# One AdaLN transformer block on one core: GpSimd's indirect transfers one tile at a time, gates two slots behind their turn

## The chip, the cores and the metric

The kernel runs on one core of a Trainium2 chip. The metric is the device time of one execution in microseconds; lower is better. A core has five engines with queues of their own: TensorE (PE, matrix products; "PEld" is its weight load), VectorE (DVE), ScalarE (ACT), GpSimd (POOL) and SyncE (SP, which issues most DMAs). Engines wait for one another through semaphores, and a DMA adds 16 to a semaphore once it has landed.

## The reference

One block with adaptive layer norm over `x` of 2 batches x 1024 tokens x 256 features, in float32:

```python
sa, ca, ga, sb, cb, gb = (silu(c) @ wmod) split in six          # ga, gb kept away from zero
h = layernorm(x) * (1 + ca) + sa
x = x + ga * attention(h)           # 16 query heads on 4 key heads, head size 128, causal softmax
h = layernorm(x) * (1 + cb) + sb
# mixture of 8 experts, 2 per token
logits = h @ gate_w.T
top_vals, top_idx = top_k(logits, 2)
w = softmax(top_vals)
y = sum_f w[f] * (h @ expert_w[top_idx[f]].T + expert_b[top_idx[f]])
x = x + gb * y
```

## The kernel before

The 2048 tokens are 16 tiles of 128: tiles 0 to 7 are batch 0, 8 to 15 batch 1. The first 800 us are attention, 32 heads one after another, TensorE busy throughout. The change lies behind it, in the expert stage. Every engine has its instructions in a fixed order, written out by hand in loops over "slots" `s`, and semaphores alone set when each may start. All products with weights are three products of halves (`hi`, `lo`).

There are three ways for a token tile to go through the experts.

*Batch 0, "slots" 0 to 22.* During attention the rows of batch 0 were scattered to DRAM, sorted by expert, into 23 slots of 128 rows. For slot `s` PE turns the rows (`turn_slot`, L1144, two slots ahead), ACT cuts the upper half (`slot_upper`, L1413), DVE the lower one (`slot_lower`, L2086), PE multiplies with the one expert (`slot_product`, L1309 and L944 to L948), ACT copies the result out (`slot_finish`, L1588), SP stores it to DRAM (L556). Later GpSimd gathers for each of the 8 tiles both chosen results of every token by two indirect DMAs (`gather`, j = 0 to 7, L884), ACT weighs the first (`weigh_first`, L1645), DVE adds the second and the residual (`join`, L2315 to L2323), SP stores the output (L565).

*Near tiles (batch 1, the first four).* Beside the slots of batch 0 they are normalised, turned (`late_step` u = 0 to 3, L1330), copied (`late_copy`, L1596) and gated (`gate`, L1342). From the logits DVE chooses the two experts (`best_two`, `best_index`, `weights_of`), counts tokens per expert (`near_counts`), PE sums the counts (`rank_again`, L1351), ACT reads them (L1624), DVE turns them into row numbers (`near_places`, parts 0 to 2; the last instruction, L2261, writes `n_place_u`). Then GpSimd scatters the four tiles to DRAM by two indirect DMAs each (`scatter_again`, L867), SP loads the 15 new slots in three DMAs (L560, `slots1_in`), and they run as slots 23 to 37. Their gathers are j = 8 to 11 (L888).

*Far tiles (batch 1, the last four, d = 0 to 3).* They go through all eight experts (`experts`, L1369), weighed by `coef` and summed on ACT and DVE (`mix_first`, `mix`, L2304). They are turned and gated too (`late_step` and `gate`, u = 4 to 7); their copies from PSUM are on ACT (`late_copy`, L1600, two activations each).

PE's order is: slots 0 to 22 with the turns and gates between them, d = 0, d = 1, slots 23 to 37, d = 2, d = 3. The joins of tiles 1 to 5 stand between slots 23 to 37 on ACT and DVE at the places that `JOIN_AT` gives; tiles 6 to 9 stand inside d = 2 and d = 3, and 10 and 11 at the very end. An engine that waits for a gather at such a place holds back what stands behind it.

GpSimd's order at the end is: 4 x 2 scatters, 8 x 2 gathers of batch 0 (the first waits until slots 0 to 22 are stored), 4 x 2 gathers of the near tiles (the first waits until slots 23 to 37 are stored), then the last sums of far tile 2 (`finish(2)`, L897 to L901). Before the change the scatters don't wait for each other, and gather j waits for gather j - 3:

```python
if j >= GATHERS:                                                    # GATHERS = 3
    pool.wait_ge(gathered[j % GATHERS], 32 * (j // GATHERS))
```

Of the kernel before, what the change touches and what calls it, by code (L numbers as in the profile page):

```python
# [30 lines left out]
ALU = mybir.AluOpType  # L31
# [32 lines left out]
GATHERS = 3  # L64
JOIN_AT = {2: 1, 4: 2, 7: 3, 9: 4, 12: 5}

# [78 lines left out]
def adaln_block(nc, x, wq, bq, wkv, bkv, wo, gate_w, expert_w, expert_b, c_in, wmod, out):  # L145
    ctx = ExitStack()
    with ctx:
# [449 lines left out]
        def _(pool):  # L597
# [327 lines left out]
        def _(pe):  # L925
# [391 lines left out]
            def late_step(u):  # L1317

                if u == 0:
                    pe.wait_ge(o_lo_set, NC * B * HEADS)  # L1320
                else:
                    pe.wait_ge(late_read, u)
                if u < HALF:
                    pe.wait_ge(row1_set, u + 1)
                    src = x_rows1[:, u, :]
                else:
                    pe.wait_ge(xn2_set, u - HALF + 1)
                    src = xn2[:, u - HALF, :]
                for k in range(KE):
                    last = pe.transpose(ps_o[:, k * P:(k + 1) * P], src[:, k * P:(k + 1) * P], ident[:, :])  # L1330
                last.then_inc(late_turn, 1)

            def gate(u):

                pe.wait_ge(late_read, u + 1)
                if u == 0:
                    pe.wait_ge(y_add, 4 * B * HEADS)
                if u == HALF:
                    pe.wait_ge(rank_set, 1)
                for k in range(KE):  # L1340
                    src = row_t1[:, u % 2, k, :] if u < HALF else h2[:, u - HALF, k, :]
                    last = pe.matmul(ps_m[:, (u % HALF) * EXPERTS:(u % HALF + 1) * EXPERTS], src, gate_t[:, k, :],  # L1342
                                     start=k == 0, stop=k == KE - 1)
                last.then_inc(gate_mm, 1)
# [11 lines left out]
            def experts(d, e2):  # L1356

                if e2 == 0:
                    pe.wait_ge(h2_hi_set, d + 1)
                if d == 0:  # L1360
                    if e2 == 2:
                        pe.wait_ge(slot_out, SLOTS)
# [15 lines left out]
            for q in range(NS - LAG, NS):  # L1378
                weigh_values(n, G - 1, q, False)
            turn_after = {2: 0, 4: 1, 6: 2, 8: 3, 12: 4, 13: 5, 14: 6, 15: 7}  # L1380
            gate_after = {3: (0,), 5: (1,), 7: (2,), 9: (3,), 15: (4,), 16: (5, 6), 17: (7,)}
            for s in range(SLOTS):
                if s + 2 < SLOTS:
                    turn_slot(s + 2)
                slot_product(s, first_e[s])
                if s < 2:
                    pe.wait_ge(y_add, n * 4 + 2 + s)
                    project(n, 1, 1, s)
                for u in gate_after.get(s, ()):
                    gate(u)  # L1390
# [20 lines left out]
        def _(act):  # L1411
# [178 lines left out]
            def late_copy(u):  # L1590

                act.wait_ge(late_turn, u + 1)
                if u < HALF:
                    if u >= 2:
                        act.wait_ge(gate_mm, u - 1)
                    nc.scalar.activation(row_t1[:, u % 2, :, :].rearrange("p k t -> p (k t)"), ps_o[:, 0:KE * P],  # L1596
                                         ACT.Copy).then_inc(late_read, 1)
                else:
                    for k in range(KE):
                        last = nc.scalar.activation(h2[:, u - HALF, k, :], ps_o[:, k * P:(k + 1) * P], ACT.Identity,  # L1600
                                                    scale=modt[:, MOD_CB, k, 1:2], bias=modt[:, MOD_SB, k, 1:2])
                    last.then_inc(late_read, 1)

# [7 lines left out]
            def read_logits(c, count):  # L1611
                act.wait_ge(gate_mm, count)
                nc.scalar.activation(c["logits"][:, :, :].rearrange("p n e -> p (n e)"), ps_m[:, 0:HALF * EXPERTS],
                                     ACT.Copy).then_inc(c["logits_set"], 1)

# [69 lines left out]
            for s in range(SLOTS):  # L1685
                if s + 2 < SLOTS:
                    slot_upper(s + 2)
                if s > 0:
                    slot_finish(s - 1)
                if s in (3, 5, 7, 9):  # L1690
                    late_copy((s - 3) // 2)
                if s == 10:
                    read_logits(near, HALF)
                if s == 12:
# [5 lines left out]
                if s in (17, 18):  # L1700
                    hidden2_hi(s - 17)
                if s == 18:
                    read_logits(late, 2 * HALF)
# [3 lines left out]
            for d in range(HALF):  # L1707
                if d == 2:
# [23 lines left out]
        def _(dve):  # L1732
# [453 lines left out]

            def weights_of(c):

                done = 2 * HALF + 1
                dve.wait_ge(c["egap_set"], 1)  # L2190
                nc.vector.tensor_scalar(c["wsum"][:, :], c["egap"][:, :], 1.0, None, ALU.add).then_inc(c["step"], 1)
                dve.wait_ge(c["step"], done)
                for f in range(FREE):
                    nc.vector.tensor_tensor(c["pick"][:, f, :, :], tiles4(iota8[:, :]),
                                            c["first"][:, :, f:f + 1].to_broadcast([P, HALF, EXPERTS]),
                                            ALU.is_equal).then_inc(c["step"], 1)
                dve.wait_ge(c["step"], done + 1)
                nc.vector.reciprocal(c["weight"][:, 0, :], c["wsum"][:, :]).then_inc(c["step"], 1)
                dve.wait_ge(c["step"], done + 4)
                nc.vector.tensor_tensor(c["weight"][:, 1, :], c["egap"][:, :], c["weight"][:, 0, :],  # L2200
                                        ALU.mult).then_inc(c["step"], 1)

            def near_counts():

                c, done = near, 2 * HALF + 6
                nc.vector.tensor_tensor(n_both[:, :, :], c["pick"][:, 0, :, :], c["pick"][:, 1, :, :],
# [56 lines left out]
            def coefficients():  # L2263
# [29 lines left out]
            def mix(d, joins):  # L2293

                par = d % 2
                for e in range(2, EXPERTS):
# [9 lines left out]
                    if e in joins:  # L2306
                        join(joins[e])

            def join(j):
# [19 lines left out]
            for s in range(SLOTS):  # L2329
                if s + 2 < SLOTS:  # L2330
                    slot_lower(s + 2)
                if s < 2:
                    add_projection(n, 1, B - 1, 1, s)
                    near_scale(s)
                    statistics(2 + s)
                if s in (2, 3):
                    near_scale(s)
                if 4 <= s < 8:
                    statistics(s)
                if s == 10:  # L2340
                    best_two(near)
                if s == 11:
                    best_index(near)
                if s == 12:
                    weights_of(near)
                if s == 13:
                    near_counts()
                if s in (15, 16, 17):
                    near_places(s - 15)
                if s in (18, 19):  # L2350
                    hidden2_lo(s - 18)
                if s == 20:
                    best_two(late)
                if s == 21:
                    best_index(late)
                if s == 22:
                    weights_of(late)
                    coefficients()
            for d in range(HALF):
# [9 lines left out]
                if d == 1:  # L2369
                    slot_lower(SLOTS)  # L2370
                    slot_lower(SLOTS + 1)
                    finish(1)
# [31 lines left out]
```

## Time and profile before

| | before |
|---|---|
| time, median of 3 runs (lowest to highest) | 902.33 us (901.48 to 905.05) |
| the profiled execution's own time | 901.97 us |
| its span, first to last instruction | 900.0 us |
| busy in the span: PE / DVE / ACT / POOL | 96% / 82% / 60% / 36% |
| mean granted TensorE clock | 0.995 of full speed |

The profile is of one execution. A row of its timeline gives the start in us, the length, the engine, the line of the kernel, the operation, output and input, how often, and in brackets how long the engine was idle before and what ended that. "To landing" of a DMA runs from the start of its issue to the moment its semaphore is complete.

### The profile page before, as it was taken

The numbers are of one execution on the slowest core, as the hardware profiler recorded it, in microseconds if no ns is written. First come the engines' busy times: TensorE is split into PE (matmuls) and PEld (weight loads), VectorE is DVE, ScalarE is ACT, GpSimd is POOL, SyncE is SP. The second block draws the span as 40 slices with busy tenths as digits, with TensorE's granted clock in tenths as the row PEclk, the third lists the DMA queues.
The fourth block names the chain that finished last, engine by engine and source line by source line (L and its number), as shares of the span: only waits on it lengthen the run. The fifth ranks groups of instructions, "written<-read, shape, count | busy, mean of one in ns | idle before, by whom it ended". The sixth has DMA issues, their size and how long they took to land.

```text
span 900.0 us, 16981 instructions
## 1 busy us (share of the span) xinstructions
PE 867.8 (96%) x5399; PEld 771.1 (86%) x5399; DVE 742.0 (82%) x1680; ACT 543.7 (60%) x1255; POOL 325.7 (36%) x398
## 2 busy tenths in 40 slices
PE   5999999999999999999999999999999999999985
PEld 5678888888888888888888888888898888888884
DVE  6777888888888888878878888888889898886576
ACT  4487666666666666664666666666666566655452
POOL 3464122222222222140534444444422225566554
PEclk9999999999999999999999999999999999999998
DMA  7000620000000000300000000000000001442473
GB/s 246 7 12 13 228 66 13 12 12 12 12 12 12 12 12 12 107 7 7 6 18 13 13 12 13 13 12 14 12 13 13 13 13 42 135 153 83 149 250 112
DMA packets 36649, 43.08 MB, mean 48 GB/s; under 512 B 3060, under 2 KB 33814, under 8 KB 36502
## 3 DMA queue, kind: packets, MB, share of 16 engines
q1 hardware_dynamic: 34216, 35.94, 12.4%
q0 software_dynamic: 2304, 6.29, 2.2%
q8 instruction: 36, 0.59, 0.3%
q14 instruction: 29, 0.24, 0.1%
q10 hardware_dynamic: 64, 0.02, 0.0%
HBM read 32.02 MB, written 15.20 MB: 52 GB/s over the span
## 4 chain that ended last, share of the span: by engine, by line
PE 91%; DVE 5%; ACT 2%; issue 1%; DMA 1%; SPq 0%; DVEq 0%; ACTq 0%
PE ps_t L1055 13%; PE ps_s L944 9%; PE ps_s L948 9%; PE ps_s L945 9%; PE ps_o L936 7%; PE ps_o L940 7%; PE ps_o L937 7%; PE ps_m L944 3%; PE ps_m L948 3%; PE ps_m L945 3%; PE ps_m L936 3%; PE ps_m L940 3%; PE ps_m L937 3%; PE ps_o L1065 1%; PE ps_t L1144 1%
## 5 line engine op out<-in xcount | busy, mean ns | idle before, releaser
L1413 ACT ACTIVATE pt_hi<-ps_t 128x512 fp32r<-128x512 f32 (+2 forms) x320 | 170.9, 534 | 124.5 <-PE ps_t L1055 124.0
L1463 ACT ACTIVATE probs<-ps_s,neg_max 128x128 f32<-128x128 f32 (+7 forms) x256 | 189.9, 742 | 79.6 <-DVE neg_max L1854 77.0
L1863 DVE TENSOR_TENSOR pt_lo<-ps_t,pt_hi 128x512 fp32r<-128x512 f32 (+2 forms) x320 | 192.2, 601 | 13.0 <-ACT pt_hi L1413 9.0
L1854 DVE TENSOR_REDUCE neg_max<-ps_s 128x1 f32<-128x128 f32 (+7 forms) x256 | 192.3, 751 | 3.7
L695 POOL TENSOR_TENSOR q_lo<-raw,q_hi 128x512 fp32r<-128x512 f32 x60 | 77.4, 1290 | 311.5 <-ACT q_hi L1413 311.5
L1055 PE MATMUL ps_t<-ident,probs 128*128 128x128 f32 x1152 | 188.6, 272 | 0.9 <-DVE pt_lo L1863 0.9
L1055 PEld LDWEIGHTS ps_t<-ident,probs 128*128 128x128 f32 x1152 | 141.8, 141 | 20.5 <-DVE pt_lo L1863 4.9
L944 PE MATMUL ps_s<-k_hi,q_hi 128*128 128x512 f32 (+2 forms) x354 | 148.4, 419 | 2.4 <-ACT probs L1463 2.4
L1901 DVE SCALAR_TENSOR_TENSOR acc<-ps_m,rsum,acc 128x256 f32<-128x256 f32 x256 | 111.3, 476 | 16.7 <-PE ps_m L948 16.1
L948 PE MATMUL ps_s<-k_hi,q_lo 128*128 128x512 f32 (+2 forms) x354 | 123.3, 348 | 0.0
L945 PE MATMUL ps_s<-k_lo,q_hi 128*128 128x512 f32 (+2 forms) x354 | 122.5, 346 | 0.0
L1848 DVE TENSOR_TENSOR ps_s<-ps_s,mask 128x128 f32<-128x128 f32 x256 | 75.4, 295 | 56.9 <-PE ps_s L948 49.5
L936 PE MATMUL ps_o<-pt_hi,v_hi 128*128 128x512 f32 (+2 forms) x320 | 119.6, 374 | 0.7 <-DVE o_lo L1868 0.7
L940 PE MATMUL ps_o<-pt_lo,v_hi 128*128 128x512 f32 (+2 forms) x320 | 115.5, 361 | 0.0
L937 PE MATMUL ps_o<-pt_hi,v_lo 128*128 128x512 f32 (+2 forms) x320 | 115.1, 360 | 0.0
L944 PEld LDWEIGHTS ps_s<-k_hi,q_hi 128*128 128x128 f32 x354 | 66.9, 189 | 8.1 <-issue 2.4
L944 PE MATMUL ps_m<-wo_hi,o_hi 128*128 128x256 f32 x256 | 72.8, 284 | 0.1
L948 PE MATMUL ps_m<-wo_hi,o_lo 128*128 128x256 f32 x256 | 72.4, 283 | 0.0
L948 PEld LDWEIGHTS ps_s<-k_hi,q_lo 128*128 128x128 f32 x354 | 66.4, 188 | 6.8
L945 PE MATMUL ps_m<-wo_lo,o_hi 128*128 128x256 f32 x256 | 72.1, 282 | 0.0
L945 PEld LDWEIGHTS ps_s<-k_lo,q_hi 128*128 128x128 f32 x354 | 67.7, 191 | 2.0
L940 PEld LDWEIGHTS ps_o<-pt_lo,v_hi 128*128 128x128 f32 x320 | 60.1, 188 | 8.3
(305 smaller groups left out, 1718.6 us busy)
## 6 DMA issues: line engine op xcount, KB each, us to landing
slot_out_dram<-y_slot SPq DMA_DIRECT2D x38, 128.0 KB
wq_raw<-in_L_attn_wq_dram SPq DMA_DIRECT2D x32, 128.0 KB, 2.3
wo_raw<-in_L_attn_wo_dram SPq DMA_DIRECT2D x32, 128.0 KB, 2.0
wkv_raw<-in_L_attn_wkv_dram SPq DMA_DIRECT2D x2, 1024.0 KB, 6.5
acc<-in_L_attn_x_dram SPq DMA_DIRECT2D x2, 1024.0 KB, 15.8
we_raw<-in_L_ffn_expert_w_dram SPq DMA_DIRECT2D x1, 2048.0 KB, 8.3
slot_rows<-slot_rows_dram SPq DMA_DIRECT2D x2, 1024.0 KB, 8.1
slot_rows_dram<-in_L_attn_x_dram SPq DMA_DIRECT2D x1, 1920.0 KB, 16.7
```

The lines of the kernel that those rows point to most:

```text
L936: nc.tensor.matmul(out_ap, a[0], b[0], start=start, stop=False)
L937: nc.tensor.matmul(out_ap, a[1], b[0], start=False, stop=False)
L940: return nc.tensor.matmul(out_ap, a[0], b[1], start=False, stop=stop)
L944: nc.tensor.matmul(out_ap, a[0], b[0], start=start, stop=False)
L945: nc.tensor.matmul(out_ap, a[0], b[1], start=False, stop=False)
L948: return nc.tensor.matmul(out_ap, a[1], b[0], start=False, stop=stop)
L1055: last = pe.transpose(ps_t[:, q % 2, col:col + P], probs[par][:, p0:p0 + P], ident[:, :])
L1413: return nc.scalar.activation(dst, src, ACT.Copy, scale=scale)
L1463: nc.scalar.activation(probs[par][:, prob_offset(i):prob_offset(i) + w], ps_s[:, i % 2, col:col + w], ACT.Exp, bias=neg_max[:, par, i:i + ...
L1854: nc.vector.tensor_reduce(neg_max[:, par, i:i + 1], ps_s[:, i % 2, col:col + w], AXIS_X, ALU.max, negate=True).then_inc(max_set, 1)
L1863: nc.vector.tensor_tensor(pt_lo[:, q % PT, lo:CH], ps_t[:, q % 2, lo:CH], pt_hi[:, q % PT, lo:CH].bitcast(F32), ALU.subtract).then_inc(pt_ ...
L1901: last = nc.vector.scalar_tensor_tensor(row, ps_m[:, i * E:(i + 1) * E], rsum[:, par, tile:tile + 1], row, ALU.mult, ALU.add)
```

## The change

Three things are changed together.

1. *Indirect transfers.* `scatter_again(m)` for m of 1 and more waits until both scatters of tile m - 1 have landed. `gather(j)` for j of 1 and more waits until both of gather j - 1 have landed. Loads, sizes and number of the DMAs are as before.
2. *Gates.* `gate(u)` now stands two slots behind `late_step(u)` (one before for some, and with the copy in between on a full ACT), and turns use two PSUM banks in alternation (`turn_bank`). The far gates have a bank of their own (`gate_bank`), so they no longer wait until the counts are read (`rank_set`).
3. *Copies.* The four copies of far tiles go from ACT (`late_copy`, two activations) to DVE (`hidden2`, two `tensor_scalar`). `weights_of` is split so that the counts come first, `rank_again` and `near_places` are moved forward, the projections of the last head, `JOIN_AT`, and the cutting of slots 23 and 24 are put elsewhere.

```diff
-JOIN_AT = {2: 1, 4: 2, 7: 3, 9: 4, 12: 5}
+JOIN_AT = {1: 1, 3: 2, 6: 3, 9: 4, 12: 5}
+        def turn_bank(u):
+            return ps_o if u % 2 == 0 else kv_bank(2)
+        def gate_bank(u):
+            return ps_m if u < HALF else kv_bank(3)
...
@@ scatter_again(m), GpSimd
                 if m == 0:
                     pool.wait_ge(n_place_set, 1)
                     pool.wait_ge(row1_set, HALF)
+                else:
+                    pool.wait_ge(scattered1, 16 * FREE * m)
@@ gather(j), GpSimd
-                if j >= GATHERS:
-                    pool.wait_ge(gathered[j % GATHERS], 32 * (j // GATHERS))
+                if j >= 1:
+                    pool.wait_ge(gathered[(j - 1) % GATHERS], 32 * ((j - 1) // GATHERS + 1))
@@ late_step(u), TensorE
                 if u == 0:
                     pe.wait_ge(o_lo_set, NC * B * HEADS)
-                else:
-                    pe.wait_ge(late_read, u)
+                elif u == HALF:
+                    pe.wait_ge(late_read, HALF)
+                elif u >= 2:
+                    pe.wait_ge(late_read, u - 1)
@@ gate(u), TensorE
-                if u == HALF:
-                    pe.wait_ge(rank_set, 1)
@@ TensorE, slots 0 to 22
-            turn_after = {2: 0, 4: 1, 6: 2, 8: 3, 12: 4, 13: 5, 14: 6, 15: 7}
-            gate_after = {3: (0,), 5: (1,), 7: (2,), 9: (3,), 15: (4,), 16: (5, 6), 17: (7,)}
+            turn_after = {2: 0, 3: 1, 5: 2, 7: 3, 10: 4, 12: 5, 14: 6, 16: 7}
+            gate_after = {4: 0, 5: 1, 7: 2, 9: 3, 12: 4, 14: 5, 16: 6, 18: 7}
...
-                if s < 2:
-                    pe.wait_ge(y_add, n * 4 + 2 + s)
-                    project(n, 1, 1, s)
+                if s in (0, 2):
+                    pe.wait_ge(y_add, n * 4 + 2 + s // 2)
+                    project(n, 1, 1, s // 2)
...
-                if s == 14:
+                if s == 13:
                     rank_again()
@@ ScalarE, slots 0 to 22
-                if s in (13, 14, 15, 16):
-                    late_copy(s - 9)
-                if s == 15:
+                if s == 14:
                     read_rank()
@@ ScalarE, d = 1
+                if d == 1:
+                    slot_upper(SLOTS)
+                    slot_upper(SLOTS + 1)
                 if d + 2 < HALF:
                     hidden2_hi(d + 2)
                 if d == 1:
-                    slot_upper(SLOTS)
-                    slot_upper(SLOTS + 1)
                     weigh_first(0)
@@ VectorE, a new function
+            def hidden2(d):
+                dve.wait_ge(late_turn, HALF + d + 1)
+                for k in range(KE):
+                    last = nc.vector.tensor_scalar(h2[:, d, k, :], turn_bank(d)[:, k * P:(k + 1) * P],
+                                                   modt[:, MOD_CB, k, 1:2], modt[:, MOD_SB, k, 1:2], ALU.mult, ALU.add)
+                last.then_inc(late_read, 1)
@@ VectorE, mix(d) and slots 0 to 22
+                    if d == 1 and e in (5, 6):
+                        slot_lower(SLOTS + e - 5)
...
+                if s in (11, 13, 15, 17):
+                    hidden2((s - 11) // 2)
                 if s == 12:
-                    weights_of(near)
-                if s == 13:
+                    picks_of(near)
                     near_counts()
-                if s in (15, 16, 17):
-                    near_places(s - 15)
+                if s == 14:
+                    weights_of(near, 2 * HALF + 3 + HALF)
+                    near_places(0)
+                if s == 15:
+                    near_places(1)
+                    near_places(2)
```

How GpSimd's queue stands at the passage from scatters to gathers, first before the change. The names are those of the code; the semaphores that an instruction waits for are in brackets:

```order
L867 DMA slot_rows_dram<-x_rows_153,n_place_u 1920x256 [waits row1_set,n_place_set]
L867 DMA slot_rows_dram<-x_rows_153,n_place_u 1920x256 x7
L884 DMA picked<-slot_out_dram,r_place_u 128x256 [waits y_stored2,y_stored3,y_stored1,y_stored0]
L884 DMA picked<-slot_out_dram,r_place_u 128x256 x5
L884 DMA picked<-slot_out_dram,r_place_u 128x256 [waits gathered0]
```

The same passage on GpSimd after the change, from the last tile's scatters on:

```order
L877 DMA slot_rows_dram<-x_rows_153,n_place_u 1920x256 [waits scattered1]
L877 DMA slot_rows_dram<-x_rows_153,n_place_u 1920x256
L894 DMA picked<-slot_out_dram,r_place_u 128x256 [waits y_stored2,y_stored3,y_stored1,y_stored0]
L894 DMA picked<-slot_out_dram,r_place_u 128x256
L894 DMA picked<-slot_out_dram,r_place_u 128x256 [waits gathered0]
```

The eight scatters were one run and the first six gathers another; now every second DMA stands behind a wait for the pair ahead of it.

The second place is on VectorE, where the row numbers of the near tiles are finished, before the change (`slot_lo` is the lower half of a slot two ahead, `n_place_u` the row numbers that the scatters need):

```order
L2236 TENSOR_REDUCE n_end<-n_order 128x8
L2086 TENSOR_TENSOR slot_lo_170<-ps_t,slot_hi_167 128x256
L2239 TENSOR_TENSOR n_base<-n_end,n_used 128x8
L2240 TENSOR_TENSOR n_slot_cube<-slot_iota,n_end 128x105
L2245 SCALAR_TENSOR_TENSOR n_rank<-n_base,n_rank 128x32
L2248 TENSOR_REDUCE n_expert<-n_slot_cube 128x15
L2086 TENSOR_TENSOR slot_lo_171<-ps_t,slot_hi_168 128x256
L2252 TENSOR_TENSOR near_pick<-near_pick,n_rank 128x32 x2
L2255 CAST n_expert_u<-n_expert 128x15
L2258 TENSOR_REDUCE n_place<-near_pick 128x4 x2
L2261 CAST n_place_u<-n_place 128x8
```

The same place on VectorE after the change (`h_209` is the far tile's copy that was on ScalarE):

```order
L2244 TENSOR_REDUCE n_end<-n_order 128x8
L2091 TENSOR_TENSOR slot_lo_172<-ps_t,slot_hi_169 128x256
L2286 TENSOR_SCALAR h_209<-ps_o,modt 128x128 x2
L2247 TENSOR_TENSOR n_base<-n_end,n_used 128x8
L2248 TENSOR_TENSOR n_slot_cube<-slot_iota,n_end 128x105
L2253 SCALAR_TENSOR_TENSOR n_rank<-n_base,n_rank 128x32
L2256 TENSOR_REDUCE n_expert<-n_slot_cube 128x15
L2260 TENSOR_TENSOR near_pick<-near_pick,n_rank 128x32 x2
L2263 CAST n_expert_u<-n_expert 128x15
L2266 TENSOR_REDUCE n_place<-near_pick 128x4 x2
L2269 CAST n_place_u<-n_place 128x8
```

One slot's lower half fewer stands between the counts and the row numbers (slot 17 now, slots 17 and 18 were there), and one far tile's copy has come in.

## Rows read from the trace of the kernel before

**Rows 1.** Timeline of VectorE, the end: the last join.

```profile
895.88 0.48 DVE L2315 SCALAR_TENSOR_TENSOR both_parts<-picked,near_weight,first_part 128x256 f32<-128x256 f32 x1
...
896.92 0.42 DVE L2323 TENSOR_TENSOR joined<-both_parts,acc 128x256 f32<-128x256 f32 x1
```

**Rows 2.** Timeline of SyncE: the load of slots 23 to 37, the last store.

```profile
850.53 1.49 SPq L560 DMA_DIRECT2D slot_rows<-slot_rows_dram  x3
...
897.74 0.43 SPq L570 DMA_DIRECT2D out_dram<-y_out  x1
```

**Rows 3.** Timeline of ScalarE: the weighing of the last gather.

```profile
892.04 0.51 ACT L1645 ACTIVATE first_part<-picked,near_weight 128x256 f32<-128x256 f32 x1 [1.95 <-DMA picked<-slot_out_dram,n_place_u]
```

**Rows 4.** Timeline of GpSimd from the first scatter to the last gather.

```profile
839.11 1.12 POOL L867 DMA_INDIRECT slot_rows_dram<-x_rows,n_place_u  x1 [14.29 <-DVE n_place_u L2261]
...
848.12 0.96 POOL L867 DMA_INDIRECT slot_rows_dram<-x_rows,n_place_u  x1 [0.30 <-issue]
849.52 0.99 POOL L884 DMA_INDIRECT picked<-slot_out_dram,r_place_u  x1 [0.44 <-issue]
...
852.07 0.95 POOL L884 DMA_INDIRECT picked<-slot_out_dram,r_place_u  x1 [0.31 <-issue]
853.32 0.95 POOL L884 DMA_INDIRECT picked<-slot_out_dram,r_place_u  x1 [0.30 <-issue]
...
859.90 1.09 POOL L884 DMA_INDIRECT picked<-slot_out_dram,r_place_u  x1 [0.65 <-DMA picked<-slot_out_dram,r_place_u]
...
869.10 0.94 POOL L884 DMA_INDIRECT picked<-slot_out_dram,r_place_u  x1 [0.30 <-issue]
880.24 0.94 POOL L888 DMA_INDIRECT picked<-slot_out_dram,n_place_u  x1 [10.20 <-DMA slot_out_dram<-y_slot]
...
889.24 0.94 POOL L888 DMA_INDIRECT picked<-slot_out_dram,n_place_u  x1 [0.30 <-issue]
```

**Rows 5.** Line L867, the eight scatters: time from issue to landing.

```profile
DMA to landing us min/median/max: 2.4/2.5/3.5
```

**Rows 6.** Line L884, the sixteen gathers of batch 0: time to landing.

```profile
DMA to landing us min/median/max: 3.1/4.4/6.7
```

**Rows 7.** Line L888, the eight near gathers: time to landing.

```profile
DMA to landing us min/median/max: 2.8/2.8/2.8
```

**Rows 8.** DMA issues from 853.2 to 853.4 us, last column us to landing.

```profile
picked<-slot_out_dram,r_place_u POOLq DMA_INDIRECT x1, 6.3
```

**Rows 9.** DMA issues from 859.8 to 861.4 us, median us to landing.

```profile
picked<-slot_out_dram,r_place_u POOLq DMA_INDIRECT x2, 3.2
```

**Rows 10.** Waits of TensorE, 806 to 845 us: total, times, longest.

```profile
PE ps_o L1330 <- ACT h L1600: 1.2, 2, 0.6
PE ps_m L1342 <- ACT n_rank L1624: 0.8, 1, 0.8
PE ps_m L1342 <- ACT row_t L1596: 0.8, 4, 0.2
```

**Rows 11.** Two stretches: busy us of PE, PEld, DVE, ACT, POOL; granted clock, DMA.

```profile
835.00:841.00 6.00, 6.00 (x42) 6.00 (x41) 2.64 (x14) 3.34 (x11) 1.59 (x2) 0.72 0.17 59
877.00:890.00 13.00, 12.97 (x59) 10.42 (x57) 8.05 (x21) 4.18 (x10) 7.63 (x8) 1.00 0.40 121
```

**Rows 12.** Timeline of VectorE: counts and row numbers of the near tiles.

```profile
829.08 0.57 DVE L2213 TENSOR_TENSOR n_before<-n_before,n_both 128x8 f32<-128x8 f32 x3
...
834.77 0.22 DVE L2236 TENSOR_REDUCE n_end<-n_order 128x8 f32<-128x64 f32 x1
...
835.96 0.16 DVE L2239 TENSOR_TENSOR n_base<-n_end,n_used 128x8 f32<-128x8 f32 x1
...
838.65 0.17 DVE L2261 CAST n_place_u<-n_place 128x8 uint32<-128x8 f32 x1
```

**Rows 13.** Timeline of ScalarE: the summed counts of the near tiles are read.

```profile
833.73 0.22 ACT L1624 ACTIVATE n_rank<-ps_m 128x40 f32<-128x40 f32 x1
```

**Rows 14.** The page's costly groups: VectorE on a 128x128 tile in PSUM.

```profile
L1848 DVE TENSOR_TENSOR ps_s<-ps_s,mask 128x128 f32<-128x128 f32 x256 | 75.4, 295 | 56.9 <-PE ps_s L948 49.5
```

More of the change, by code:

```diff
@@ L1329, in late_step @@
                 for k in range(KE):
-                    last = pe.transpose(ps_o[:, k * P:(k + 1) * P], src[:, k * P:(k + 1) * P], ident[:, :])
+                    last = pe.transpose(turn_bank(u)[:, k * P:(k + 1) * P], src[:, k * P:(k + 1) * P], ident[:, :])
                 last.then_inc(late_turn, 1)
@@ L1337, in gate @@
                     pe.wait_ge(y_add, 4 * B * HEADS)
-                if u == HALF:
-                    pe.wait_ge(rank_set, 1)
                 for k in range(KE):
                     src = row_t1[:, u % 2, k, :] if u < HALF else h2[:, u - HALF, k, :]
-                    last = pe.matmul(ps_m[:, (u % HALF) * EXPERTS:(u % HALF + 1) * EXPERTS], src, gate_t[:, k, :],
+                    last = pe.matmul(gate_bank(u)[:, (u % HALF) * EXPERTS:(u % HALF + 1) * EXPERTS], src, gate_t[:, k, :],
                                      start=k == 0, stop=k == KE - 1)
@@ L1360, in experts @@
                 if d == 0:
+                    if e2 == 1:
+                        pe.wait_ge(late["logits_set"], 1)
                     if e2 == 2:
@@ L1385, in _ @@
                 slot_product(s, first_e[s])
-                if s < 2:
-                    pe.wait_ge(y_add, n * 4 + 2 + s)
-                    project(n, 1, 1, s)
-                for u in gate_after.get(s, ()):
-                    gate(u)
+                if s in (0, 2):
+                    pe.wait_ge(y_add, n * 4 + 2 + s // 2)
+                    project(n, 1, 1, s // 2)
+                if s in gate_after:
+                    gate(gate_after[s])
                 if s in turn_after:
                     late_step(turn_after[s])
-                if s == 14:
+                if s == 13:
                     rank_again()
@@ L1592, in late_copy @@
                 act.wait_ge(late_turn, u + 1)
[L1593 to L1602, printed above, removed]
+                if u >= 2:
+                    act.wait_ge(gate_mm, u - 1)
+                nc.scalar.activation(row_t1[:, u % 2, :, :].rearrange("p k t -> p (k t)"), turn_bank(u)[:, 0:KE * P],
+                                     ACT.Copy).then_inc(late_read, 1)
             def hidden2_hi(d):
@@ L1612, in read_logits @@
                 act.wait_ge(gate_mm, count)
-                nc.scalar.activation(c["logits"][:, :, :].rearrange("p n e -> p (n e)"), ps_m[:, 0:HALF * EXPERTS],
-                                     ACT.Copy).then_inc(c["logits_set"], 1)
+                nc.scalar.activation(c["logits"][:, :, :].rearrange("p n e -> p (n e)"),
+                                     gate_bank(count - 1)[:, 0:HALF * EXPERTS], ACT.Copy).then_inc(c["logits_set"], 1)
             def gap_exponential(c):
@@ L1689, in _ @@
                     slot_finish(s - 1)
[L1690 to L1691 removed]
+                if s in (3, 4, 6, 8):
+                    late_copy((3, 4, 6, 8).index(s))
                 if s == 10:
                     read_logits(near, HALF)
[L1694 removed]
+                if s == 13:
                     gap_exponential(near)
[L1696 to L1698 removed]
+                if s == 14:
                     read_rank()
[L1700 to L1702 removed]
+                if s in (16, 17):
+                    hidden2_hi(s - 16)
+                if s == 19:
                     read_logits(late, 2 * HALF)
@@ L2185, in best_index, with picks_of @@
                 nc.vector.tensor_copy(c["first"][:, :, :], c["index"][:, :, 0:FREE]).then_inc(c["step"], 1)
[L2187 to L2192, printed above, removed]
+            def picks_of(c):
+                dve.wait_ge(c["step"], 2 * HALF + 1)
                 for f in range(FREE):
@@ L2196, in weights_of @@
                                             ALU.is_equal).then_inc(c["step"], 1)
+            def weights_of(c, done):
+                dve.wait_ge(c["egap_set"], 1)
+                nc.vector.tensor_scalar(c["wsum"][:, :], c["egap"][:, :], 1.0, None, ALU.add).then_inc(c["step"], 1)
                 dve.wait_ge(c["step"], done + 1)
                 nc.vector.reciprocal(c["weight"][:, 0, :], c["wsum"][:, :]).then_inc(c["step"], 1)
-                dve.wait_ge(c["step"], done + 4)
+                dve.wait_ge(c["step"], done + 2)
                 nc.vector.tensor_tensor(c["weight"][:, 1, :], c["egap"][:, :], c["weight"][:, 0, :],
@@ L2203, in near_counts @@
             def near_counts():
-                c, done = near, 2 * HALF + 6
+                c, done = near, 2 * HALF + 3
+                dve.wait_ge(c["step"], done)
                 nc.vector.tensor_tensor(n_both[:, :, :], c["pick"][:, 0, :, :], c["pick"][:, 1, :, :],
@@ L2331, in _ @@
                     slot_lower(s + 2)
[L2332 to L2337, printed above, removed]
+                if s == 0:
+                    near_scale(0)
+                    statistics(2)
+                    near_scale(1)
+                    add_projection(n, 1, B - 1, 1, 0)
+                if s == 1:
+                    statistics(3)
+                if s == 2:
+                    add_projection(n, 1, B - 1, 1, 1)
+                    near_scale(2)
+                if s == 3:
+                    near_scale(3)
                 if 4 <= s < 8:
                     statistics(s)
-                if s == 10:
+                if s == 11:
                     best_two(near)
-                if s == 11:
                     best_index(near)
+                if s in (11, 13, 15, 17):
+                    hidden2((s - 11) // 2)
                 if s == 12:
-                    weights_of(near)
-                if s == 13:
+                    picks_of(near)
                     near_counts()
-                if s in (15, 16, 17):
-                    near_places(s - 15)
+                if s == 14:
[4 more added lines that the diff above has]
+                    near_places(2)
                 if s in (18, 19):
@@ L2353, in _ @@
                     best_two(late)
+                    best_index(late)
                 if s == 21:
-                    best_index(late)
+                    picks_of(late)
                 if s == 22:
-                    weights_of(late)
+                    weights_of(late, 2 * HALF + 3)
                     coefficients()
@@ L2369, in _ @@
                 if d == 1:
-                    slot_lower(SLOTS)
-                    slot_lower(SLOTS + 1)
                     finish(1)
```

## The prediction

> **What bounds the kernel now.** I read the end first and went back. The last join ends at 897.34 us (896.92 + 0.42) and the span at 900.0, after the last store at 897.74 [rows 1, 2]. So from the last join's end to the span's end it is 2.66 us. That join's first half is the last gather's: it is issued at 889.24, lands 2.8 us later, and ScalarE, which sat idle 1.95 us for it, starts at 892.04 [rows 3, 4, 7]. So GpSimd's queue of indirect transfers already ends on the path at the very end. From the landing to the last join's end 5.3 us pass, of which only about 2.0 are needed: 0.51 for the weighing [rows 3] and 1.46 from the start of `both_parts` to the end of `joined` [rows 1]. The rest is VectorE's backlog.
>
> Then I followed that queue back. Its 16 gathers of batch 0 run from 849.52 to 869.10; then GpSimd sits idle for 10.20 us until slots 23 to 37 are stored, and starts the near gathers at 880.24 [rows 4]. Before that the eight scatters run from 839.11 to 848.12, and they wait 14.29 us for the row numbers `n_place_u`. The reader is to see two things here. The issues follow each other every 1.25 to 1.29 us ((848.12 - 839.11) / 7 = 1.29; 853.32 - 852.07 = 1.25), while one takes 2.4 to 6.7 us to land [rows 5 to 7]. So two to five are under way at once, and the rate is that of the issue, not of the landing. And the queue has 10.2 us of slack, no more.
>
> **The change part by part.**
>
> *The waits between tiles.* After the change a pair costs one spacing, the landing of its second half, and the wake of GpSimd: 1.25 + L + w, in place of 2.5. For w, one gather issued at 853.32 landed 6.3 us later, at 859.62, and GpSimd went on at 859.90 [rows 4, 8]: w = 0.28. For L the rows bound it. Scatters: 2.4 to 3.5, median 2.5. Gathers of batch 0: 3.1 to 6.7, median 4.4; these numbers hold with up to three tiles in the queue, so one alone may be quicker, and 2.8 (near gathers, all eight alike) is the lowest that any gather shows. I take 2.5 for scatters, which is their median; 4.4 for the first two gather pairs, which run beside the load of slots 23 to 37, as those did that took 6.3; 3.2 for the other six, as the two at 859.90 and after show [rows 9]; and 2.8 for the near ones. The periods are 1.29 + 2.5 + 0.28 = 4.07 (scatters), 5.93, 4.73 and 4.33 us.
>
> *When the chain starts.* In the trace the counts of the near tiles end at 829.65, are read back at 833.73, `n_end` ends at 834.99, and the row numbers at 838.82 [rows 12, 13]. The reading came late because `rank_again` stood behind slot 14 and two far turns that waited 0.6 us each for ScalarE's copies, and `read_rank` behind another copy [rows 10]. Now it stands right behind slot 13: 4.1 us become some 1.5. From `n_end` on, 3.8 us hold two slots' lower halves and their waits; now one slot's half (0.4), a far copy and the nine small instructions (estimated at 0.16 apiece from the lengths in rows 12, 1.4 us) follow without a gap: 2.4. The counts themselves come about 1 us earlier: four gates lose 0.2 us of waiting each [rows 10], and they stand a slot ahead, against one far copy that comes in. Sum: 2.6 + 1.4 + 1 = 5.0, so row numbers at 833.8 (832.8 to 836). A far copy on VectorE is not in the trace; the nearest row is 0.295 us for 128x128 in PSUM [rows 14], so two make 0.6 a tile. On ScalarE they go, and nothing waits for ScalarE there any more.
>
> *The sum along GpSimd.* First scatter 833.8 + 0.29 = 834.1 (the trace has 0.29 from 838.82 to 839.11). The fourth pair starts three periods later, at 846.3, its second half at 847.6, and the first gather 1.40 after that, at 849.0 (as 848.12 to 849.52). The trace has 849.52. So what the earlier row numbers win, the three waits between scatters spend. The load of the new slots, too, starts at 847.6 + 2.5 = 850.1 in place of 850.53 [rows 2], and no slot stage can begin much sooner. Then two gather pairs at 5.93 give 860.9, six at 4.73 give 889.3. There the near gathers start, 9 us later than before: the 10.2 us of slack are used up, and the slots' stores, which set 880.24 before, no longer decide. Three periods of 4.33 give 902.3, and the last landing is at 902.3 + 1.25 + 2.8 = 906.3, where the trace has 892.04. VectorE has no backlog by then, since its other sums of far tiles were done while it waited, so 2.0 to the last join's end and 2.66 to the span's end remain: 911.0. GpSimd's `finish(2)` is queued behind the last gather, but its store is the last in SyncE's order in either kernel. The profiled execution took 901.97 against a span of 900.0, so 1.97 lie around it: 913. (That execution lies 0.36 below the median of the runs, 902.33, which I leave out of the sum.)
>
> *What TensorE gains and why it doesn't show.* Its waits for copies and counts (1.2 + 0.8 + 0.8 us, rows 10) go, and most of what a stretch of 6 us right behind them lost at a granted clock of 0.72, between the lower (1.2 GHz) and the upper (2.4 GHz) of its two levels [rows 11]. I count 4 us for slots 0 to 22. But d = 1 then meets the load of slots 23 to 37, which is not earlier, and between those slots stand the weighings of tiles 1 to 5, whose gathers now come every 4.7 to 5.9 us. ScalarE waits at each, and the cuts and copies of the following slots are queued behind it, so TensorE is held to that pace. Cutting slots 23 and 24 earlier, the new `JOIN_AT` and the projections save TensorE waits at places that are then set by gathers; I cost them at nothing. Without that cover they would be a gain of 1 to 3 us.
>
> *A rule weighed.* The landing of a pair is now paid at each of eleven more places, and the rows say 2.8 at least for a gather. The Trainium skill (DMA: Bandwidth & Descriptors, section Anatomy of one DMA — SWDGE (gpsimd) path) gives a transfer from GpSimd as 2.0 us plus its bytes over 436e3 per us, most of it the confirmation of the last write; for 128 KB that is 2.3 us, an estimate from that page. The scatters' 2.4 agrees; the gathers' 2.8 to 6.7 does not, and the sum goes by the rows.
>
> **The rivals.**
>
> A. *Alone in the queue, gathers land as fast as scatters.* If the 3.1 to 6.7 us are only queueing behind the neighbours, and one tile alone lands in the 2.4 us of the fastest scatter, the period is 1.25 + 2.4 + 0.28 = 3.93. Then 849.0 + 8 x 3.93 = 880.4, just where the slots' stores were, three more and 3.65 to the last landing: 895.9, span 900.5, time 902.5, no change. It decides from a mean L of about 2.7 downwards. For it: the load on the queue falls. Against: the near gathers show 2.8 eight times, with little else under way. Chance 0.08. The 2.3 us of the Trainium skill's page (DMA: Bandwidth & Descriptors, same section) would bring this case about.
>
> B. *The clock goes with the stalls.* The stretch at 0.72 followed stalls of 0.6 to 0.8 us [rows 11]. The gather waits stall TensorE about 1 to 2 us, five times. If it came out of them at its lower level, 1.2 GHz, and stayed there for d = 2 and d = 3, these would take 26 us in place of 13 [rows 11]. Slots 23 to 37 end about 2.5 us after gather 5 lands (849.0 + 11.86 + 3 x 4.73 + 1.25 + 3.2 = 879.5), at 882, so TensorE ends at 908; two mixes, three sums and two joins at about 1.5 us each and the store bring 916, time 918. Against: in the second stretch the clock is 1.00 throughout. Chance 0.11.
>
> C. *The waits cost less than they look, and the slot stage decides.* If the row numbers came earlier still and the last half landed before its neighbour's issue was done, only the 4 us of TensorE would show: 898. No row has a landing below 2.4 us. Chance 0.03.
>
> **How the numbers follow.** My forecast, the queue of GpSimd as worked out, has 0.78. About 0.5% is what a measurement of this kernel can tell from no change, so slower begins at 906.8. The floor of my case, 2.8 for every gather and the row numbers 1 us sooner, gives 906.3; I put 0.05 of the 0.78 there. So slower has 0.73 + 0.11 (B) = 0.84; same 0.05 + 0.07 of A = 0.12; faster 0.01 of A + 0.03 (C) = 0.04. The range: from 905, below my floor, to 921. For the upper end, L = 4.4 for all gathers of batch 0 adds 6 x 1.2 = 7.2, which gives 920; the first two pairs at 6.3 would add 3.8 alone. A and C are left outside.
>
> **What would show it.** In the profile of the changed kernel: row numbers near 834; scatter pairs every 4.1 us, the last landing near 850; gather pairs at 4.5 to 6 us, each ended by the DMA ahead of it; the near gathers starting near 889 behind gather 7 and not behind the slots' stores; ScalarE waiting for gathers between slots 23 and 37; the last landing near 906 and the last join 2 us behind it. It is wrong if gathers land in under 2.7 us, if GpSimd still idles for the stores at the near gathers, or if TensorE ends the chain.

## The result, and the profile after

| | before | after |
|---|---|---|
| time, median | 903.01 us (8 runs) | 916.87 us (7 runs, 915.19 to 917.68) |
| ratio after / before | | 1.0151, 95% interval 1.0134 to 1.0168 |
| the profiled execution's own time, its span | 901.97, 900.0 us | 916.65, 914.7 us |

The changed kernel is 1.5% slower. The forecast was 913, with 905 to 921 as the range. Besides the seven runs there are the profiled execution and one more of 920.40; with both the median is the same.

GpSimd's timeline in the changed kernel shows where the time is. It answers to [rows 4] of before.

```profile
835.16 1.12 POOL L877 DMA_INDIRECT slot_rows_dram<-x_rows,n_place_u  x1 [9.90 <-DVE n_place_u L2269]
836.58 0.96 POOL L877 DMA_INDIRECT slot_rows_dram<-x_rows,n_place_u  x1 [0.30 <-issue]
839.25 0.96 POOL L877 DMA_INDIRECT slot_rows_dram<-x_rows,n_place_u  x1 [1.70 <-DMA slot_rows_dram<-x_rows,n_place_u]
...
844.28 0.96 POOL L877 DMA_INDIRECT slot_rows_dram<-x_rows,n_place_u  x1 [2.81 <-DMA slot_rows_dram<-x_rows,n_place_u]
...
850.78 0.99 POOL L894 DMA_INDIRECT picked<-slot_out_dram,r_place_u  x1 [0.30 <-issue]
852.08 0.95 POOL L894 DMA_INDIRECT picked<-slot_out_dram,r_place_u  x1 [0.30 <-issue]
858.36 0.94 POOL L894 DMA_INDIRECT picked<-slot_out_dram,r_place_u  x1 [5.33 <-DMA picked<-slot_out_dram,r_place_u]
...
862.54 0.98 POOL L894 DMA_INDIRECT picked<-slot_out_dram,r_place_u  x1 [1.99 <-DMA picked<-slot_out_dram,r_place_u]
...
867.33 0.95 POOL L894 DMA_INDIRECT picked<-slot_out_dram,r_place_u  x1 [2.50 <-DMA picked<-slot_out_dram,r_place_u]
...
892.42 1.10 POOL L898 DMA_INDIRECT picked<-slot_out_dram,n_place_u  x1 [2.65 <-DMA picked<-slot_out_dram,r_place_u]
...
907.10 0.95 POOL L898 DMA_INDIRECT picked<-slot_out_dram,n_place_u  x1 [0.30 <-issue]
```

Every second issue, but for the first scatter and the first gather, now follows a stretch of idle time that a DMA ended. The near gathers start at 892.42 behind a gather of batch 0, no longer behind the slots' stores.

The chain of work that ended last, followed back from the end, runs along this queue. Its pieces give start, length and what it was; "issue" after a DMA is the time from the landing to the next issue:

```profile
852.08 6.02 DMA picked<-slot_out_dram,r_place_u
858.10 0.26 issue
858.36 0.94 POOL picked L894
859.30 0.30 issue
859.61 2.68 DMA picked<-slot_out_dram,r_place_u
...
907.10 2.91 DMA picked<-slot_out_dram,n_place_u
910.04 0.52 ACT first_part L1651
```

The same queue's waits in total, from 800 us on (total, times, longest):

```profile
POOL picked L894 <- DMA picked<-slot_out_dram,r_place_u: 21.3, 7, 5.3
...
POOL picked L898 <- DMA picked<-slot_out_dram,n_place_u: 6.7, 3, 2.3
POOL slot_rows_dram L877 <- DMA slot_rows_dram<-x_rows,n_place_u: 6.2, 3, 2.8
...
POOL picked L898 <- DMA picked<-slot_out_dram,r_place_u: 2.7, 1, 2.7
```

The span's 14.7 us can be laid out stage by stage on this queue, from its starts here and in [rows 4]:

| stage | before | after | difference |
|---|---|---|---|
| first scatter | 839.11 | 835.16 | -3.95 |
| first scatter to first gather | 10.41 | 15.62 | +5.2 |
| first gather to first near gather | 30.72 | 41.64 | +10.9 |
| first near gather to last landing | 11.80 | 17.62 | +5.8 |
| last landing to the span's end | 7.96 | 4.66 | -3.3 |

The last landing is read from ScalarE, which goes on at 910.04 as it did at 892.04 in [rows 3]. The three rows are ScalarE's weighing, VectorE's last operation and SyncE's last store of the changed kernel; they answer to [rows 1 to 3]:

```profile
910.04 0.51 ACT L1651 ACTIVATE first_part<-picked,near_weight 128x256 f32<-128x256 f32 x1 [3.91 <-DMA picked<-slot_out_dram,n_place_u]
```
```profile
911.63 0.43 DVE L2341 TENSOR_TENSOR joined<-both_parts,acc 128x256 f32<-128x256 f32 x1
```
```profile
912.46 0.43 SPq L578 DMA_DIRECT2D out_dram<-y_out  x1
```

VectorE's last join ends 2.0 us behind the landing: the backlog of before is gone, and that gives 3.3 us back.

What the rearrangement was to do, it does. These are VectorE's row numbers and ScalarE's reading of the counts in the changed kernel, against [rows 12, 13]:

```profile
828.80 0.57 DVE L2221 TENSOR_TENSOR n_before<-n_before,n_both 128x8 f32<-128x8 f32 x3
...
832.47 0.22 DVE L2244 TENSOR_REDUCE n_end<-n_order 128x8 f32<-128x64 f32 x1
...
832.93 0.72 DVE L2286 TENSOR_SCALAR h<-ps_o,modt 128x128 f32<-128x128 f32 x2
...
834.70 0.17 DVE L2269 CAST n_place_u<-n_place 128x8 uint32<-128x8 f32 x1
```
```profile
830.99 0.21 ACT L1630 ACTIVATE n_rank<-ps_m 128x40 f32<-128x40 f32 x1
```

From the counts' end to the reading it takes 1.6 us (4.1 before), from there to the row numbers 3.9 (5.1 before). TensorE's waits in slots 0 to 22, from 808 to 847 us, are down to 1.0 us. Before they were 3.1: the 2.8 of [rows 10], and 0.3 for a slot's lower half that those rows leave out.

```profile
PE ps_s L1352 <- DVE h L2286: 0.7, 1, 0.7
PE ps_s L958 <- DVE slot_lo L2091: 0.3, 1, 0.3
```

And this is what becomes of the time that TensorE won. From 847 us on it stands for the load of the new slots, then for one slot's lower half, which is queued on VectorE behind the last sums of far tile 1 and the join of tile 0, and then for copies that ScalarE makes late because it waits for gathers:

```profile
PE ps_s L1319 <- ACT y_slot L1600: 3.6, 3, 1.3
PE ps_t L1154 <- DMA slot_rows<-slot_rows_dram: 3.6, 1, 3.6
PE ps_t L1154 <- DVE slot_lo L2091: 2.2, 1, 2.2
```

ScalarE's late copy looks like this, the first of three: it weighs when the gather has landed, and copies the slot's result out behind that.

```profile
872.28 0.51 ACT L1651 ACTIVATE first_part<-picked,r_weight 128x256 f32<-128x256 f32 x1 [1.66 <-DMA picked<-slot_out_dram,r_place_u]
...
872.96 0.37 ACT L1600 ACTIVATE y_slot<-ps_s 128x256 f32<-128x256 f32 x1
```

Four stretches of the changed kernel (busy us of PE, PEld, DVE, ACT, POOL; granted clock; DMA share; GB/s), two of them those of [rows 11]:

```profile
835.00:841.00 6.00, 6.00 (x51) 5.81 (x51) 4.78 (x27) 3.87 (x13) 3.53 (x4) 1.00 0.46 158
...
856.00:862.00 6.00, 6.00 (x29) 5.00 (x29) 2.58 (x7) 2.40 (x7) 1.89 (x2) 0.72 0.84 276
...
877.00:890.00 13.00, 10.53 (x59) 8.73 (x58) 6.05 (x15) 5.04 (x14) 5.68 (x6) 1.00 0.49 143
890.00:900.00 10.00, 7.06 (x32) 5.50 (x30) 5.65 (x14) 1.86 (x4) 3.94 (x4) 1.00 0.31 91
```

The low clock has moved from 835 to 841 us, where the waits are gone, to 856 to 862, right behind the 3.6 us wait for the load. 0.72 lies between its two levels, 1.2 and 2.4 GHz; in the two stretches from 877 to 900 us it is at the upper one.

### The profile page after: what moved, and what is told of

It reads as the page before. It is cut to its first block, busy times and chain, and to the rows that moved or that the text cites. A ratio compares the mean times of both kernels' runs of the same rounds, so it can differ in the third digit from the quotient of the medians.

```text
span 914.7 us, 16979 instructions
## 1 busy us (share of the span) xinstructions
PE 869.2 (95%) x5399; PEld 771.4 (84%) x5399; DVE 743.2 (81%) x1688; ACT 541.8 (59%) x1247; POOL 325.7 (36%) x398
## 4 chain that ended last, share of the span: by engine, by line
PE 84%; DMA 5%; DVE 5%; issue 2%; POOL 2%; ACT 1%; SPq 0%; POOLq 0%; DVEq 0%; ACTq 0%
PE ps_t L1065 13%; PE ps_s L954 8%; PE ps_s L958 7%; PE ps_s L955 7%; PE ps_o L946 7%; PE ps_o L950 7%; PE ps_o L947 7%; PE ps_m L954 3%; PE ps_m L958 3%; PE ps_m L955 3%; PE ps_m L946 3%; PE ps_m L950 3%; PE ps_m L947 3%; DMA picked<-slot_out_dram,r_place_u 3%; PE ps_o L1075 1%
## 6 DMA issues: line engine op xcount, KB each, us to landing
acc<-in_L_attn_x_dram SPq DMA_DIRECT2D x2, 1024.0 KB, 15.6
```

## The experiments

Two theories stood against each other: the queue of GpSimd as worked out ahead ("queue"), and the rearrangement itself, that is copies on VectorE, gates and joins at new places ("rearrangement"). The median of the kernel before, run beside each, was 903.2 to 903.3.

**The gathers' waits undone.**

```diff
-                if j >= 1:
-                    pool.wait_ge(gathered[(j - 1) % GATHERS], 32 * ((j - 1) // GATHERS + 1))
+                if j >= GATHERS:
+                    pool.wait_ge(gathered[j % GATHERS], 32 * (j // GATHERS))
```

> The changed kernel with the old wait of the gathers (gather j waits for gather j - 3); the waits between scatters and all else of the change stay. Queue theory (the waits between gather pairs make the time): gathers of batch 0 are issued every 1.25 us again and GpSimd idles for the slots' stores once more; only the load of slots 23 to 37 stays at about 851 to 852 us, so the near gathers start at 880 to 884 us and the time is 901 to 905 us. Rearrangement theory (the new order of gates, copies on VectorE and joins makes the time): the gathers start sooner, the time stays at 914 to 917 us.

Measured: 904.23 us, ratio 1.0015 (1.0005 to 1.0025). The near gathers start behind the slots' stores again. GpSimd's first near gather in this kernel:

```profile
883.85 1.02 POOL L898 DMA_INDIRECT picked<-slot_out_dram,n_place_u  x1 [11.50 <-DMA slot_out_dram<-y_slot]
```

Without the gathers' waits the kernel is 12.6 us faster (916.87 - 904.23). What is left, new order and scatter waits together, comes out 1.0 us above before (903.22). The load of the new slots tells why. It starts at 852.73, in [rows 2] at 850.53. But this profiled execution was 2.4 us late before the changed stage began: GpSimd's last instruction on `bias_planes`, which the change leaves alone, starts at 800.37 in it and at 798.01 before. From equal starts the load is even with before: the earlier row numbers are spent between the scatters.

**The scatters' waits undone.**

```diff
-                else:
-                    pool.wait_ge(scattered1, 16 * FREE * m)
```

> The changed kernel without the waits between scatters; the waits between gather pairs stay. Queue theory: the last scatter is issued 5 us sooner (about 844 us), the first gather starts at about 845 to 846 us in place of 850.8, and everything behind it comes 5 us sooner: 910 to 913 us. Rearrangement theory: no change, 916 to 918 us.

Measured: 910.14 us, ratio 1.0083 (1.0067 to 1.0100), 6.7 us below the changed kernel. Last scatter and first gather in it:

```profile
843.45 0.96 POOL L875 DMA_INDIRECT slot_rows_dram<-x_rows,n_place_u  x1 [0.30 <-issue]
844.71 0.99 POOL L892 DMA_INDIRECT picked<-slot_out_dram,r_place_u  x1 [0.30 <-issue]
```

The first gather is 6.1 us earlier, of which 0.7 is the earlier first scatter (834.44), and everything behind it follows.

**Both undone.**

> The changed kernel with none of the new waits: the old waits of scatters and gathers, the new order of gates, copies and joins. Queue theory: the load of slots 23 to 37 starts at about 846 us, 4 us sooner than in the kernel before, TensorE's slots end 4 us sooner, and the near gathers with them: 896 to 900 us, 3 to 6 us below the kernel before. Rearrangement theory: 910 us and more.

Its edit is that of the two above together. Measured: 898.98 us, ratio 0.9960 (0.9945 to 0.9974). So the rearrangement by itself is a gain of 4.2 us, and not the cause of the loss. The load of the new slots starts at 847.65 here, and the near gathers have slack again, 12.09 us of it:

```profile
845.23 0.96 POOL L875 DMA_INDIRECT slot_rows_dram<-x_rows,n_place_u  x1 [0.31 <-issue]
...
879.16 0.94 POOL L896 DMA_INDIRECT picked<-slot_out_dram,n_place_u  x1 [12.09 <-DMA slot_out_dram<-y_slot]
```

**The waits alone, on the kernel before.**

```diff
+                else:
+                    pool.wait_ge(scattered1, 16 * FREE * m)
...
-                if j >= GATHERS:
-                    pool.wait_ge(gathered[j % GATHERS], 32 * (j // GATHERS))
+                if j >= 1:
+                    pool.wait_ge(gathered[(j - 1) % GATHERS], 32 * ((j - 1) // GATHERS + 1))
```

> The kernel before with the new waits alone: scatters wait for the tile before, gathers for the gather before; gates, copies and joins as they were. Queue theory: the row numbers come at 838.8 us, some 5.5 us later than they would in the changed kernel from the same start, and the queue behind them takes as long as there: 920 to 925 us. Rearrangement theory: about the time of the kernel before, 901 to 905 us.

Measured: 921.03 us, ratio 1.0217 (1.0189 to 1.0245). The waits cost 17.8 us on the old order and 17.9 on the new one (916.87 - 898.98); the new order gains 4.2 without them (903.2 - 898.98) and 4.2 with them (921.03 - 916.87). So the two parts add, as far as the times can tell: this run's four times lie between 919.81 and 925.48, and its interval is 2.5 us to either side. In the new order the scatters' waits alone cost 5.3 (904.23 - 898.98) and the gathers' alone 11.2 (910.14 - 898.98), together 17.9. That is 1.5 more than the sum of the two (16.4), which is not clear of the noise: each of the four medians has an interval of 0.9 to 1.5 us to either side.

**Two tiles under way.**

```diff
-                if j >= 1:
-                    pool.wait_ge(gathered[(j - 1) % GATHERS], 32 * ((j - 1) // GATHERS + 1))
+                if j >= 2:
+                    pool.wait_ge(gathered[(j - 2) % GATHERS], 32 * ((j - 2) // GATHERS + 1))
```

> The changed kernel, but gather j waits for gather j - 2 in place of j - 1; the waits between scatters stay. Queue theory: with two tiles under way a landing (about 1.25 + 3 + 0.26 = 4.5 us from a tile's first issue) fits into the 5.0 us that two tiles' issues take, so the wait costs nothing where landings stay under 3.4 us; only the first tiles, beside the load of the new slots, pay. 903 to 907 us, near the kernel whose gathers wait for j - 3 (904.2). If instead each wait costs a wake and a landing however deep the queue is, it stays at 912 to 917 us.

Measured: 904.11 us, ratio 1.0010 (1.0000 to 1.0020), the same as with three. Two of the waits in its queue, one beside the load and one behind it:

```profile
858.98 0.95 POOL L894 DMA_INDIRECT picked<-slot_out_dram,r_place_u  x1 [2.35 <-DMA picked<-slot_out_dram,r_place_u]
...
870.31 0.94 POOL L894 DMA_INDIRECT picked<-slot_out_dram,r_place_u  x1 [0.35 <-DMA picked<-slot_out_dram,r_place_u]
```

The wait is there, and away from the load it ends with the issue of the tile between: 0.35 us idle, where an issue without any wait has 0.30. So it is not the waiting instruction that costs, but a landing with nothing issued beside it. The equal times alone don't show that these waits are free. The gathers of batch 0 take 2.6 us longer from first to last issue than with three tiles (874.18 - 851.89 against 871.26 - 851.58), spent beside the load; the idle time before the near gathers, 7.96 us here and 11.50 there, takes that up.

**One transfer under way.**

```diff
+                    if f > 0:
+                        pool.wait_ge(scattered1, 16 * (FREE * m + f))
...
+                    if f > 0:
+                        pool.wait_ge(gathered[j % GATHERS], 32 * (j // GATHERS) + 16 * f)
```

> The changed kernel with a wait between the two transfers of a tile too, so that one indirect transfer is under way at a time: 16 waits more (4 in scatters, 12 in gathers). Queue theory: each costs landing + wake - spacing, 2.4 + 0.26 - 1.27 = 1.4 us for a scatter and 2.9 + 0.26 - 1.25 = 1.9 us for a gather, in sum 4 x 1.4 + 12 x 1.9 = 28 us: 940 to 948 us. If landings are quick when nothing else is in the queue (2.4 us and less, the rival of the prediction), the gathers cost 1.4 at most and the first half no longer delays the second: 935 us and less.

Measured: 942.11 us, ratio 1.0425 (1.0410 to 1.0440), 25.2 us above the changed kernel. That is 1.6 per added wait; 28 in all were expected. A transfer that is alone in GpSimd's queue lands like this (median us in the last column, 830 to 945 us):

```profile
picked<-slot_out_dram,r_place_u POOLq DMA_INDIRECT x16, 2.9
slot_rows_dram<-x_rows,n_place_u POOLq DMA_INDIRECT x8, 2.4
picked<-slot_out_dram,n_place_u POOLq DMA_INDIRECT x8, 2.7
```

The gathers' medians are 2.7 and 2.9 and none lands in under 2.7, so the fast landing of rival A doesn't exist, even for a transfer with the queue to itself. Up to the first gather the scatters' four waits add 5.4 us (21.0 from the first scatter against 15.6; 1.4 each, as expected). From there to the last issue the gathers' twelve add 19.3 (75.6 against 56.3; 1.6 each in place of 1.9). Alone a gather of batch 0 lands in 2.9, as the second of a pair in 3.5 on average in the changed kernel (worked out below), so a part of that landing goes with its neighbour, though less than rival A needs.

**A better version.** In the kernel without the new waits TensorE still stood 2.2 us in one piece for a slot's lower half, queued on VectorE behind `finish(1)` and `join(0)`:

```profile
PE ps_t L1152 <- DVE slot_lo L2089: 2.2, 1, 2.2
```

Both were moved behind the first cuts, and the joins of tiles 1 to 3 one place later:

```diff
-JOIN_AT = {1: 1, 3: 2, 6: 3, 9: 4, 12: 5}
+JOIN_AT = {1: 0, 2: 1, 4: 2, 7: 3, 9: 4, 12: 5}
...
+                        if s == SLOTS:
+                            finish(1)
```

(with the stores of both on SyncE, and ScalarE's `weigh_first(0)`, moved accordingly).

> The changed kernel without the new waits, and with VectorE's last sums of far tile 1 and the join of tile 0 moved behind the cuts of slots 25 and 26 (their stores too), the join of tile 1 one place later. In the profile of the kernel without the new waits TensorE stands 2.2 us for the lower half of a slot that is queued behind these sums. Queue theory: GpSimd has 12 us of slack there, so the path is TensorE's slots and the end comes 1 to 3 us sooner: 896 to 898 us. If the near gathers' landings and joins at the end set the time by themselves, no change: 899 us.

Measured: 898.00 us, ratio 0.9945 (0.9931 to 0.9959). It is the fastest kernel here, 5.3 us below before. TensorE's waits for lower halves from 842 us on fell from 2.2 to 0.9:

```profile
PE ps_t L1152 <- DVE slot_lo L2087: 0.9, 3, 0.4
```

The interval overlaps that of the kernel without the new waits (0.9945 to 0.9974), so the last microsecond is not shown by the times, though the shorter wait is.

## Why the prediction was right

*The queue of GpSimd sets the end.* Right, and shown twice: the chain that ended last runs along it, and undoing the waits takes the 17.9 us away, while putting them on the old order brings 17.8 (interval 2.5 to either side). Wrong is that the queue was on the path at the very end already before the change. There the last landing (892.04) lay 5.3 us before the end of the last join, of which 3.3 were VectorE's backlog, as the prediction says itself, and the chain that ended last goes through TensorE up to 886.8 us and from there through VectorE:

```profile
886.57 0.24 PE ps_s L948
...
896.92 0.42 DVE joined L2323
```

So the change moved the path onto the queue. The sum is not hurt, for it starts from the last landing without the backlog.

*The row numbers come 5.0 us sooner.* The first scatter was put at 834.1 and came at 835.16. But this profiled execution was 1.8 us late before the changed stage began: an untouched GpSimd instruction, the last of `bias_planes`, starts at 799.85 in it and at 798.01 before. Its granted clock was 0.91 from 30 to 50 us, between the two levels, and 1.00 there in the profile of before (20 x 0.09 = 1.8). Why is open: the kernel without the scatters' waits, with the same order, has 1.00 there too, the others with this order 0.91 to 0.93. The kernels without one or both waits, the same up to there, have their first scatter at 834.44, 835.95 and 836.23. From equal starts the gain is 5.8. Of its parts the reading of the counts (2.5 us, 2.6 worked out) and the way from `n_end` on (1.7, 1.4 worked out) came as said; the counts came 2.1 sooner where 1 was estimated, and from the reading to `n_end` it took 0.4 longer.

*The three waits between scatters spend it.* Right: 15.6 us to the first gather, 14.9 were worked out. One of the three pairs took 5.0 in place of 4.07, with a landing at the upper end of [rows 5].

*Gather pairs of 5.93, then 4.73, then 4.33.* The first two took 7.58 and 4.18, together 11.8 (11.9 worked out). That sum is right by luck, for two errors cancel: only the first pair meets most of the load, and its second half lands in 6.0 us; the second pair's, in 2.7; both were taken as 4.4. The other six took 5.0 each on average ((892.42 - 862.54) / 6), not 4.73: with 1.25 for the spacing and 0.26 for the wake, the landing L is 3.5 where 3.2 was taken. The near ones took 4.5, 4.4 and 4.5. These two terms are mis-sized, by 1.5 and 0.6 us in sum.

*The tail of 4.66 us.* It measured 4.66 (914.7 - 910.04). The sum was 3.7 short of the span: 1.06 for the first scatter, 0.7 for the scatters, 1.3 for the gathers of batch 0, 0.6 for the near ones.

*TensorE gains 4 us that don't show.* Right: its gain turned into 3.6 us of waiting for the load, which is not earlier, and into waits for ScalarE, as said. Undoing the waits brought 4.2 us to light. That figure holds TensorE's gain and the earlier load that lets it show; with the load even with before and the same order (the gathers' waits undone), nothing of it shows.

*Rivals.* A is out by the landings of single transfers. B: the clock did fall behind a stall, for the stretch 856 to 862, but it came back. From 862 to 900 us, behind the waits of 2.2 and 1.1 to 1.3 us, it is 1.00, so d = 2 and d = 3 ran at the upper level. C: no wait passed at once.

*The rule weighed.* The estimate of 2.3 us from the Trainium skill (DMA: Bandwidth & Descriptors, section Anatomy of one DMA — SWDGE (gpsimd) path) fits the scatters alone (2.4) and not the gathers alone (medians 2.7 and 2.9). The Trainium skill also states there that most of the fixed cost is the confirmation of the end and not the setup; no run here splits a landing in two, so none can show it.

## What to carry to other kernels

Compare a queue's landing time with the spacing of its issues. Where the landing is the longer (here 2.9 against 1.25 us), a wait for the transfer ahead costs about the difference each time (here 1.6), once the queue's slack is used up. A wait for the last tile but one cost nothing where that landing fitted into the issues between, and 2.6 us in all beside the load, where it didn't. Read the slack from the one long idle stretch in the queue, and let the chain start from what now ends last. A stage that is made faster ahead of a queue gains at most what the queue's own start moves: here the row numbers came 5.8 us sooner, and 4.2 showed at the end.

## What the runs showed of the hardware

- A gather into the core's memory (128 rows of 1 KB) that is alone in GpSimd's queue lands in 2.7 to 2.9 us (medians of the kernel with one transfer under way), a scatter to DRAM of the same size in 2.4. With up to three tiles in the queue the gathers show a median of 4.2 (the kernel without the new waits), yet each issue still follows the last after 1.25 to 1.5 us, but for one wait of 0.87: a longer landing in a filled queue was hardly a lower rate.
- Beside the load of 1920 KB for the new slots, a gather took 6.0 us. In the kernel with one transfer under way GpSimd stood 5.6 us for the gather issued at 860.14, just behind that load (858.24), where it stands 2.0 to 2.6 for the others.
- A wait for a DMA's semaphore costs GpSimd 0.26 us from the landing to the next issue, no more than the 0.30 that stands between any two issues.
